# Expert tiles of two parts with an expert each, second weights kept on chip, and a new order on SyncE

### What does this kernel compute?

```python
xn = layernorm(x)
# attention: 16 heads of 8 channels, per sequence of 256
q = (xn @ Wq + bq); k = ((xn @ Wk + bk) @ Wl + bl); v = ((xn @ Wv + bv) @ Wl + bl)
attn = softmax(einsum('bhqd,bhkd->bhqk', q, k) / sqrt(8))
a = (attn @ v) @ Wo + bo
# experts: w1 is 8 x 128 x 512, w2 is 8 x 512 x 128
logits = (xn @ gate_w + gate_b) / 0.9
gate_probs = softmax(where(in the top 2, logits, -inf))
h = gelu(xn @ w1[e] + b1[e])
f = layernorm(sum over e of gate_probs[e] * (h @ w2[e] + b2[e])) * ln_g + ln_b
out = x + a + f
```

### What does the change do?

- A tile of 256 slots has two parts of 128, each of an expert of its own. A group's list is padded to parts: 20, 36 and 20 tiles come to 76. The blocks' shares of tiles follow (`SHARE`).
- The record now holds `w1` and the biases of an expert, and is loaded once a part, into a ring of 7 parts (it was 4 tiles). `w2` of all eight experts (2 MB) is loaded into SBUF at the start and stays; TensorE reads the two experts' numbers of a tile into registers and takes the down product's moving operand at that address.
- The up product, the gelu and the bias are issued for each part; rows of a tile lie part by part.
- SyncE reads the denominators and the numerators of the block before (`load_num`) behind the first tile's work, not ahead of it.
- To make room, `mT` has one buffer for two sides, and several routing tiles lie in `yg` and `fin`.

```diff
+TS, SUB, SUBS = 2 * P, P, 2
-TILES = tuple(2 * n * P // TS + E - 1 for _, n in GROUPS)
+TILES = tuple(-(-(2 * n * P // SUB + E - 1) // SUBS) for _, n in GROUPS)
-SHARE = (0, 6, 6, 6, 5, 7, 7, 7, 7, 7, 7, 7, 7, 6, 0, 0)
+SHARE = (0, 5, 5, 5, 5, 7, 6, 6, 6, 6, 7, 6, 6, 6, 0, 0)
-WB, XB, YB, YG = 4, 6, 4, 3
+WB, XB, YB, YG = 7, 6, 4, 3
...
-            def load_w(q):
-                sp.wait_ge(te_ready, group_of(q) + 1)
-                if q >= WB:
-                    sp.wait_ge(y_done, q - WB + 1)
-                expert = sp.value_load(te[0:1, q:q + 1], min_val=0, max_val=E - 1)
-                sp.dma_start(w1_buf[:, q % WB, :], w1[bass.ds(expert, 1), :, :].rearrange("e d f -> d (e f)")
-                             ).then_inc(w_loaded[q % WB], 16)
-                sp.dma_start(rec_buf[:, q % WB, :], wrec[bass.ds(expert, 1), :, :].rearrange("e p r -> p (e r)")
-                             ).then_inc(w_loaded[q % WB], 16)
+            def load_w(part):
+                sp.wait_ge(te_ready, group_of(part // SUBS) + 1)
+                if part >= WB:
+                    sp.wait_ge(y_done, (part - WB) // SUBS + 1)
+                expert = sp.value_load(te[0:1, part:part + 1], min_val=0, max_val=E - 1)
+                sp.dma_start(w_buf[:, part % WB, :], wrec[bass.ds(expert, 1), :, :].rearrange("e p r -> p (e r)")
+                             ).then_inc(w_loaded[part % WB], 16)
...
             def after_tile(q):
...
-                if q + WB < NTILE:
-                    load_w(q + WB)
+                for part in range(SUBS * q + WB, min(SUBS * q + WB + SUBS, SUBS * NTILE)):
+                    load_w(part)
...
             def max_half(b):
...
-                load_num(b - 1)
                 if b >= LAST:
+                    load_num(b - 1)
                     return
                 for i in range(1, STEPS):
...
                     if i <= len(qs) - 1:
                         after_tile(qs[i - 1])
+                    if i == 1:
+                        load_num(b - 1)
...
             def gelu(q):
...
-                    nc.scalar.activation(h[:, q % 2, c, :], c_ps[:, c // 2, c % 2 * TS:(c % 2 + 1) * TS], ACT.Gelu,
-                                         bias=rec_buf[:, q % WB, B1 + c:B1 + c + 1]).then_inc(gelu_done, 1)
+                    for i in range(SUBS):
+                        last = nc.scalar.activation(h[:, q % 2, c, i * SUB:(i + 1) * SUB],
+                                                    c_ps[:, c // 2, c % 2 * TS + i * SUB:c % 2 * TS + (i + 1) * SUB], ACT.Gelu,
+                                                    bias=w_buf[:, (SUBS * q + i) % WB, B1 + c:B1 + c + 1])
+                    last.then_inc(gelu_done, 1)
...
             def up(q, c_free):
...
-                    last = nc.tensor.matmul(c_ps[:, c // 2, c % 2 * TS:(c % 2 + 1) * TS], w1_buf[:, q % WB, c * P:(c + 1) * P],
-                                            xgT[:, q % 2, :], start=True, stop=True)
+                    for i in range(SUBS):
+                        last = nc.tensor.matmul(c_ps[:, c // 2, c % 2 * TS + i * SUB:c % 2 * TS + (i + 1) * SUB],
+                                                w_buf[:, (SUBS * q + i) % WB, c * P:(c + 1) * P], xgT[:, q % 2, i * SUB:(i + 1) * SUB],
+                                                start=True, stop=True)
...
             def down(q, b_free):
                 pe.wait_ge(gelu_done, FC * q + FC)
+                if q == 0:
+                    pe.wait_ge(w2_in, 16 * E)
+                experts = [pe.value_load(te[0:1, at:at + 1], min_val=0, max_val=E - 1) for at in (SUBS * q, SUBS * q + 1)]
                 pe.wait_ge(*b_free)
                 for u in range(2):
                     for c in range(FC):
                         last = nc.tensor.matmul(b_ps[:, u * P:(u + 1) * P], h[:, q % 2, c, u * P:(u + 1) * P],
-                                                rec_buf[:, q % WB, W2 + c * P:W2 + (c + 1) * P],
+                                                w2_all[:, bass.ds(experts[u], 1), c, :].rearrange("p e d -> p (e d)"),
                                                 start=c == 0, stop=c == FC - 1)
```

More of the change, by code:

```diff
@@ L31 @@
 NT = NB * T
-TS = 2 * P
+TS, SUB, SUBS = 2 * P, P, 2
 GROUPS = ((0, 16), (16, 32), (48, 16))
@@ L38 @@
 NMAX = max(n for _, n in GROUPS)
-TILES = tuple(2 * n * P // TS + E - 1 for _, n in GROUPS)
+TILES = tuple(-(-(2 * n * P // SUB + E - 1) // SUBS) for _, n in GROUPS)
 TILE0 = tuple(sum(TILES[:g]) for g in range(NG))
 NTILE = sum(TILES)
-KMAX = NMAX * P // TS
+KMAX = NMAX * P // SUB
 PAD = NMAX // 2
 BIG = 1.0e30
-SHARE = (0, 6, 6, 6, 5, 7, 7, 7, 7, 7, 7, 7, 7, 6, 0, 0)
+SHARE = (0, 5, 5, 5, 5, 7, 6, 6, 6, 6, 7, 6, 6, 6, 0, 0)
 FIRST = tuple(sum(SHARE[:b]) for b in range(NB + 1))
 assert FIRST[NB] == NTILE and TILE0[1] in FIRST
-W2, B1, B2, REC = 0, FF, FF + FC, FF + FC + D
-WB, XB, YB, YG = 4, 6, 4, 3
+B1, B2, REC = FF, FF + FC, FF + FC + D
+WB, XB, YB, YG = 7, 6, 4, 3
 PSLOTS = 4
@@ L180, in build @@
         thr = sb("thr", [P, KMAX])
-        tno = sb("tno", [P, max(TILES)])
+        tno = sb("tno", [P, SUBS * max(TILES)])
         half = sb("half", [P, 16])
@@ L187, in build @@
         vare, rstd, nmr = sb("vare", [P, 4, T]), sb("rstd", [P, 4, T]), sb("nmr", [P, 4, T])
-        xTf = sb("xTf", [P, 2, BLK])
         xT = sb("xT", [P, 2, BLK], F32R)
@@ L193, in build @@
         mx = sb("mx", [P, T, H])
-        mT = sb("mT", [H // 2, 2, BLK], F32R)
+        mT = sb("mT", [H // 2, BLK], F32R)
         prob = sb("prob", [P, PSLOTS, 2, BLK])
@@ L198, in build @@
         xres = sb("xres", [P, T, D])
-        z = sb("z", [P, NT, E])
         m1, m2, dm = sb("m1", [P, NT]), sb("m2", [P, NT]), sb("dm", [P, NT])
         gates = sb("gates", [P, NT, 2])
-        eq, wt = sb("eq", [P, NMAX, E]), sb("wt", [P, NMAX, E])
         wm = sb("wm", [P, NMAX])
-        sel0, sel1 = sb("sel0", [P, NMAX, E]), sb("sel1", [P, NMAX, E])
-        run = [sb(f"run{i}", [P, PAD + NMAX, E]) for i in range(2)]
         above = sb("above", [P, E, KMAX])
@@ L210, in build @@
         ahead = sb("ahead", [P, E, E])
-        upto = sb("upto", [P, max(TILES), E])
-        te_f = sb("te_f", [P, max(TILES)])
-        te = sb("te", [P, NTILE], I32)
+        te_f = sb("te_f", [P, SUBS * max(TILES)])
+        te = sb("te", [P, SUBS * NTILE], I32)
         dest_f = sb("dest_f", [P, NMAX, 2])
         dest = sb("dest", [P, NT, 2], I32)
-        w1_buf, rec_buf = sb("w1_buf", [P, WB, FF]), sb("rec_buf", [P, WB, REC])
+        w_buf = sb("w_buf", [P, WB, REC])
+        w2_all = sb("w2_all", [P, E, FC, D])
         xg = sb("xg", [P, XB, 2, D])
@@ L226, in build @@
         fin = sb("fin", [P, FINS, T, D])
+        xTf = yg[:, 1, :, :, :].rearrange("p (a t) k d -> p a (t k d)", a=2)
+        eq, wt, sel0, sel1 = (yg[:, 2, i, :, :].rearrange("p k (n e) -> p (k n) e", e=E) for i in range(T))
+        run = [fin[:, i, :, :].rearrange("p t (n e) -> p (t n) e", e=E)[:, 0:PAD + NMAX, :] for i in (1, 2)]
+        upto = fin[:, 3:5, :, :].rearrange("p c t (n e) -> p (c t n) e", e=E)
+        z = fin[:, 5, :, :].rearrange("p t (n e) -> p (t n) e", e=E)
         s_ps = ps("s_ps", [P, 2, 2, BLK])
@@ L253, in build @@
         cleared = [sem(f"cleared{i}") for i in range(2)]
+        w2_in = sem("w2_in")
         sent = [sem(f"sent{g}") for g in range(NG)]
@@ L284, in build @@
         W_FIRST, W_SMALL = 16 * 9, 16 * 7
-        WREC_DMAS = 16 * (E + 2)
+        WREC_DMAS = 16 * 3
         STRIPS = 16 * 8
@@ L316, in load_xg @@
                 rows = slice((q - TILE0[g]) * TS, (q - TILE0[g] + 1) * TS)
-                sp.dma_start(xg[:, q % XB, :, :].rearrange("p u d -> p (u d)"),
-                             xs_dram[SLOTS[g]][rows, :].rearrange("(p u) d -> p (u d)", u=2)).then_inc(xg_loaded[q % XB], 16)
+                sp.dma_start(xg[:, q % XB, :, :], xs_dram[SLOTS[g]][rows, :].rearrange("(u p) d -> p u d", u=2)
+                             ).then_inc(xg_loaded[q % XB], 16)
             def after_tile(q):
@@ L323, in after_tile @@
                 rows = slice((q - TILE0[g]) * TS, (q - TILE0[g] + 1) * TS)
-                sp.dma_start(y_dram[g][rows, :].rearrange("(p u) d -> p (u d)", u=2),
-                             ysb[:, q % YB, :, :].rearrange("p u d -> p (u d)")).then_inc(y_stored[q % YB], 16)
+                sp.dma_start(y_dram[g][rows, :].rearrange("(u p) d -> p u d", u=2), ysb[:, q % YB, :, :]
+                             ).then_inc(y_stored[q % YB], 16)
                 if q + XB < NTILE and (g > 0 or group_of(q + XB) == 0):
                     load_xg(q + XB)
-                if q + WB < NTILE:
-                    load_w(q + WB)
+                for part in range(SUBS * q + WB, min(SUBS * q + WB + SUBS, SUBS * NTILE)):
+                    load_w(part)
             def store_hl(strips, t, src, stored):
@@ L354, in store_m @@
                 sp.wait_ge(mT_ready, 2 * b + side + 1)
-                sp.dma_start(m_dram[side], mT[:, side, :].bitcast(F32)).then_inc(m_stored[side], 16)
```

(44 more changed lines are left out.)

### Where does the old version spend its time?

The page is one execution under the profiler, slowest core; times in us unless marked ns, Lnnn a source line. Parts: engine busy times, 40 slices in busy tenths (PEclk is TensorE's granted clock), DMA queues, the critical chain, the costliest instruction groups (busy, mean ns, idle before and its releaser), DMA issues.

```text
span 1004.4 us, 19505 instructions
## 1 busy us (share of the span) xinstructions
PE 842.6 (84%) x7149; PEld 602.8 (60%) x7149; DVE 633.1 (63%) x1254; ACT 484.5 (48%) x779; POOL 362.4 (36%) x368
## 2 busy tenths in 40 slices
PE   5578898798988789899898998989899898776776
PEld 4454675657757466675756666576676757433333
DVE  7765657656576545646565563746567778676673
ACT  3315465355553536556364653737456463333332
POOL 3471200066372104745114010105427076642423
PEclk9557899989897899999899998999999999675557
DMA  7867675956647467694856748377674957243221
GB/s 278 195 199 253 192 220 177 280 186 177 177 142 212 145 164 214 182 266 146 239 185 185 197 136 238 124 205 224 184 219 137 251 198 203 63 137 64 69 54 38
DMA packets 121022, 179.66 MB, mean 179 GB/s; under 512 B 21360, under 2 KB 61936, under 8 KB 120928
## 3 DMA queue, kind: packets, MB, share of 16 engines
q1 hardware_dynamic: 91568, 127.40, 42.8%
q10 hardware_dynamic: 21168, 34.24, 12.9%
q0 software_dynamic: 8192, 16.79, 5.8%
HBM read 115.06 MB, written 65.36 MB: 180 GB/s over the span
## 4 chain that ended last, share of the span: by engine, by line
PE 59%; DVE 21%; issue 11%; DMA 4%; POOL 2%; SPq 2%; ACT 1%; ACTq 0%; POOLq 0%; DVEq 0%
PE c_ps L1381 15%; PE ab_ps L1391 14%; PE ab_ps L1348 8%; DVE mx L954 7%; PE s_ps L1335 3%; PE s_ps L1313 3%; PE ab_ps L1195 2%; DVE o_sb L976 2%; POOL xs_dram L519 2%; PE ab_ps L1358 2%; PE c_ps L1313 2%; PE ab_ps L1197 2%; PE ab_ps L1196 2%; PE ab_ps L1302 1%; DVE ysb L968 1%
## 5 line engine op out<-in xcount | busy, mean ns | idle before, releaser
L682 ACT ACTIVATE prob<-s_ps 128x1024 f32<-128x1024 f32 x256 | 253.4, 1024 | 191.7 <-PE s_ps L1335 191.7
L954 DVE TENSOR_REDUCE mx<-s_ps 128x4 f32<-128x1024 f32 x146 | 171.3, 1217 | 96.7 <-PE s_ps L1313 96.6
L675 ACT ACTIVATE h<-c_ps,rec_buf 128x256 f32<-128x256 f32 x340 | 137.1, 471 | 186.1 <-PE c_ps L1381 185.8
L1381 PE MATMUL c_ps<-xgT,w_buf 128*128 128x256 f32 x680 | 182.7, 416 | 43.9 <-issue 33.6
L1391 PE MATMUL ab_ps<-rec_buf,h 128*128 128x128 f32 x1360 | 177.0, 286 | 10.2 <-DVE mT L962 8.5
L1391 PEld LDWEIGHTS ab_ps<-rec_buf,h 128*128 128x128 f32 x1360 | 167.2, 201 | 16.0 <-issue 12.5
L1381 PEld LDWEIGHTS c_ps<-xgT,w_buf 128*128 128x128 f32 x680 | 134.4, 208 | 68.8 <-issue 38.2
L1348 PE MATMUL ab_ps<-prob,V 128*16 128x256 f32 x2048 | 156.4, 430 | 2.9
L543 POOL TENSOR_TENSOR num<-num,rden 128x512 f32<-128x512 f32 x15 | 19.1, 1275 | 372.2 <-DMA rden<-r_dram 336.1
L954 DVE TENSOR_REDUCE mx<-c_ps 128x4 f32<-128x1024 f32 x110 | 134.3, 1221 | 16.5 <-PE c_ps L1313 15.7
L519 POOL DMA_INDIRECT xs_dram<-xn,dest x128 | 123.8, 967 | 47.0 <-issue 37.3
(11 more groups left out here) (166 smaller groups left out, 858.5 us busy)
## 6 DMA issues: line engine op xcount, KB each, us to landing
rec_buf<-wrec SPq DMA_DIRECT2D x85, 322.0 KB
w_buf<-in_w SPq DMA_DIRECT2D x85, 256.0 KB
q_dram<-q_hl SPq DMA_DIRECT2D x48, 256.0 KB
k_dram<-k_hl SPq DMA_DIRECT2D x48, 256.0 KB
Qs<-q_dram ACTq DMA_DIRECT2D x60, 192.0 KB
Ks<-k_dram ACTq DMA_DIRECT2D x60, 192.0 KB
xg<-xs_dram SPq DMA_DIRECT2D x85, 128.0 KB, 5.2
y_dram<-ysb SPq DMA_DIRECT2D x85, 128.0 KB, 5.6
```

The costliest lines, as they stand in the source:

```text
L675: nc.scalar.activation(h[:, q % 2, c, :], c_ps[:, c // 2, c % 2 * TS:(c % 2 + 1) * TS], ACT.Gelu, bias=rec_buf[:, q % WB, B1 + c:B1 + c + ...
L682: nc.scalar.activation(prob[:, n % PSLOTS], s_ps[:, n % 2], ACT.Exp, scale=SCALE).then_inc(exp_done, 1)
L954: nc.vector.tensor_reduce(mx[:, 2 * s:2 * s + 2, 4 * g + j:4 * g + j + 2].rearrange("p u j -> p j u"), banks.rearrange("p j (u k) -> p j u ...
L1381: last = nc.tensor.matmul(c_ps[:, c // 2, c % 2 * TS:(c % 2 + 1) * TS], w1_buf[:, q % WB, c * P:(c + 1) * P], xgT[:, q % 2, :], start=True ...
```

### What were the times without the change?

| | before |
|---|---|
| median of 3 runs | 1008.11 us (1005.07 to 1016.66) |
| profiled execution | 1006.24 us, span 1004.4 us |
| TensorE busy, matmuls / weight loads | 842.6 us (84%) / 602.8 us (60%) |
| VectorE / ScalarE / GpSimd busy | 633.1 / 484.5 / 362.4 us |
| mean DMA rate | 179 GB/s |
| granted TensorE clock | 0.86 on the mean; 0.96 from 370 to 850 us, 0.64 and 0.57 behind it |
| chain that ended last | TensorE 59%, VectorE 21%, issue 11%, DMA 4% |

### Faster or slower?

The kernel now needs 2.0% more time.

The changed kernel takes 1031.26 us (median of 4 runs, 1028.81 to 1035.28); the kernel before took 1010.97 us beside it. The ratio is 1.0205, with a 95% interval from 1.0129 to 1.0281: slower by about 2%. Medians and ranges here are over all runs of a kernel; ratios and intervals leave out the slow runs, those over 1.5% above its fastest.

The account below looks back on a forecast made before the run. The prediction took TensorE to set the pace in the middle of the kernel. It summed 1008 - 40 (nine tiles) - 30 (new order) + 38 (reads) + 4 (activations) to about 980 us, between 925 and 1040.

Parts of the forecast that it names:

- TensorE sets the pace in the middle of the kernel: Middle of the kernel: TensorE busy 53 to 54 us of every 60, its chain mostly the tiles' two products.
- nine tiles fewer are worth 9 x 4.4 = 40 us: TensorE's up records, down records and transpose per tile: nine tiles fewer save about 40 us.
- The new order on SyncE takes back 30 us of some 50 us of stalls: SyncE's queue: denominators' read behind the first tile's work lets weights start earlier, recovering 30 of about 50 us.
- Seven single parts are less than four tiles: Weights' ring: being shorter, it moves the stall before the up product one tile earlier instead of removing it.
- TensorE's reads of the experts' numbers cost 0.5 us a tile, 38 us: TensorE, two reads per tile: most hide behind queued matmuls, about 0.5 us a tile staying, +38 us.
- at worst 1.5 us a tile, and 1055 us: If TensorE cannot look past the two reads: 114 us lost instead of 38, kernel about 1055 us.
- a chance of 0.25: Whole kernel: chance given to its being slower by over 1%; 0.62 for faster by over 1%, 0.13 within 1%.
- The split activations cost 4 us: Twice as many activations add perhaps 0.3 us a block, +4 us.

### Why was the prediction wrong?

The main cause of the measured outcome has two halves. The loss is what the change itself costs: its ring holds only seven parts, and TensorE reads two experts' numbers a tile. With a ring of eight parts the kernel took 1019.4 us instead of 1031.3, and with TensorE's reads left out as well 1006.9 us, 1.002 of the kernel before (0.9965 to 1.0076): the loss of 20 us is undone. The missing gain is the bytes: the middle of the kernel waits for first weights that DMA engines already full do not bring faster, and the change, with nine tiles fewer, moves as many bytes. 85 tiles brought 256 + 322 = 578 KB of weights each, 50.3 MB; 76 tiles bring 2 x 322 = 644 KB each, 50.1 MB (a KB is 1024 bytes here). All transfers together are 179.66 MB before and 178.31 MB after. With the ring of eight, no reads on TensorE, and the second parts' loads cut from 322 to 66 KB, the kernel took 977.1 us, 0.9735 of before (0.9635 to 0.9835); with these loads whole and all else alike, the 1006.9 us. So the bytes of the weights are worth 30 us. How much the kernel before would gain by fewer bytes was not run; that the nine tiles come through once the bytes are gone is therefore likely, not shown.

- **TensorE sets the pace in the middle of the kernel; nine tiles fewer are worth 9 x 4.4 = 40 us.** The price of the work was nearly right: the two products and the turning of the rows fell from 395.5 to 364.9 us, 31 us. That it comes off the time was wrong. TensorE was busy some 53 us of 60, but of the rest over half, 16 of 27 us from 430 to 670, was waits for weights, at DMA shares near 1 (0.94 to 1.06), and work taken off TensorE does not make the weights come sooner. With the ring of eight and no reads the nine tiles fewer left the time where it was (1006.9 us). TensorE as a whole was busy only 17 us less in the changed kernel, and 31 us less in the run at 977.1 us; the up product's same 1216 records took 171.2 us in the one and 158.4 in the other, so records at a low granted clock behind the stalls are the larger part of the difference.

- **The new order on SyncE takes back 30 us of some 50 us of stalls.** This is the step that failed. It read the cause of a stall from what stood ahead of the load in SyncE's queue. With the new order alone in the kernel before, the waits were 32.7 us where they had been 33.6, only in 17 pieces instead of 11, and the kernel took 1004.2 us against 1008.6, a ratio of 0.9908 (0.9808 to 1.0008). In its block 8 the DMA engines had shares of 0.99 to 1.02 through the stalls, so a load issued earlier joins transfers that fill the engines already. In the changed kernel the waits for weights are 52.0 us, 18 us more than before, where the forecast took 30 of the 50 us back.

- **Seven single parts are less than four tiles.** Foreseen, but too small in the sum, as a mere shift of the stall. A ring of eight parts halved the waits, 52.0 to 25.7 us, and took the time from 1031.3 to 1019.4 us. It did no more; the loads, asked for earlier, then took 6.4 us to land instead of 5.0. The waits hang on SyncE's own reads of experts' numbers too: without these, and with the ring of seven, they were 32.6 us; what that is worth in time (1024.2 us) was not clear of the scatter.

- **TensorE's reads of the experts' numbers cost 0.5 us a tile, 38 us; at worst 1.5 us a tile, and 1055 us.** The mechanism was right and the size off. Taken away, the reads were worth 12 us, 0.16 us a tile (1019.4 to 1006.9 us with the ring of eight; 988.9 to 977.1 us with fewer bytes, where the ranges overlap). So the kernel came out slower, as the forecast allowed with a chance of 0.25, but not for the reason that it gave. In the changed kernel only 24 gaps of at most 0.8 us stand where the reads are, 13.9 us in all; SyncE spends 0.9 to 1.3 us from one issue to the next with such a read between, so most of it seems to hide behind matmuls queued on TensorE. The Trainium skill, "Advanced Engine Details and Errata", section "Sequencer and Instruction Queues", says that a sequencer can read and queue further engine instructions while a control instruction runs. If a register read is such an instruction, the gaps, fewer and shorter than two reads a tile, agree with this.

- **The split activations cost 4 us.** ScalarE's gelu rose from 137.1 to 166.0 us in all, and TensorE's waits for it from under 1 us to 3.9 us, as forecast.

Against the sum of 980 us: the waits for weights came out 48 us worse than forecast (30 us less foretold, 18 us more found), TensorE's busy time 23 us worse (40 against 17), the reads 24 us better (38 against 13.9). That is 980 + 48 + 23 - 24 = 1027 us, near the 1031 us measured. It is a sum of one trace's busy and idle times, and leaves some 8 us of smaller waits out.

The Trainium skill, "DMA: Bandwidth & Descriptors", section "Specifications", gives some 358 GB/s as the limit of HBM for one core. In the windows around the stalls of block 8 the 16 engines had shares of 0.95 to 1.05 at 221 to 304 GB/s, so with this kernel's transfers the engines are full below that figure; the share, not the rate, told it.

### What carries over to other kernels?

Before work is taken off the busiest engine, look at the windows in which it does not run: if it waits for a load there at a DMA share near 1, try first what fewer bytes give, since a change that keeps the bytes may keep the time. Count the bytes per stage and not per tile; halving what a tile pads saves no bytes if every half then brings a whole record. Asking earlier helped only in part here: the new order left the waits as they were, and a deeper ring halved them. Look whether the time from issue to landing grows. And before a buffer is cut to make room, price what it hides: one part fewer in the ring cost 12 us.

### What did the runs show of the hardware?

- Reading a number from SBUF into a register took SyncE about 1.0 us (from the end of the rows' issue at 554.26 + 0.41 = 554.67 to the weights' issue at 555.71; 0.9 to 1.3 us in nearly all other tiles from 440 to 700). Two such reads a tile on TensorE cost 0.16 us a tile of the kernel's time.
- After a stall of 3.15 us, with the DMA engines full, TensorE's granted clock was 0.50 for the next 5 us (1.2 GHz), so that 16 records took 3.75 us instead of 2.02, and the stall cost half as much again (1.73 us). It is not so behind every stall of that length: after waits of 3.44 and 3.22 us in the two blocks before, 16 records took 2.02 us.
- 128-column records with a weight load each took nearly as long in sum as half as many of 256 columns: at the full granted clock 16 of them 1.95 to 2.10 us, where 8 had taken 1.9 to 2.0 us, so the split of the up product in two parts cost TensorE 0.1 us a tile at most.
- A load of 322 KB took 5.0 us from issue to landing in the changed kernel, 6.4 with a ring of eight that asks for it earlier, and 4.1 with that ring and 20 of the 178 MB gone.
